# Expert counts kept per row and added by the ones matrix, and a PSUM copy placed ahead of two roundings

**Profile.** How to read it: one execution, slowest core, us unless ns; L and a number is a source line. 1 busy time by engine, 2 the same in 40 slices (tenths; PEclk the granted TensorE clock), 3 DMA queues, 4 the chain that set the end, 5 groups by cost and what they waited for, 6 DMA issues and landing times.

```text
span 1502.8 us, 31417 instructions
## 1 busy us (share of the span) xinstructions
PE 1480.0 (98%) x8994; PEld 1334.6 (89%) x8994; DVE 1122.5 (75%) x2770; ACT 959.1 (64%) x2414; POOL 1020.9 (68%) x1172
## 2 busy tenths in 40 slices
PE   8999999999999999999999999999999999999998
PEld 6889999898989899898989999898989999888898
DVE  6777777778687777878687777778687777776677
ACT  4666666666566675666566665656666666757665
POOL 4666676758676766758576776758576776747664
PEclk9999999999999999999999999999999999999999
DMA  8555110111011110111011110111011110105122
GB/s 157 95 98 99 58 42 25 45 44 32 33 47 41 47 41 23 44 44 36 29 46 41 47 41 23 44 44 40 28 43 41 47 41 27 42 25 167 47 61 97
DMA packets 62290, 77.79 MB, mean 52 GB/s; under 512 B 19424, under 2 KB 50384, under 8 KB 62240
## 3 DMA queue, kind: packets, MB, share of 16 engines
q1 hardware_dynamic: 60096, 73.01, 17.1%
q0 software_dynamic: 2144, 4.16, 0.9%
HBM read 63.24 MB, written 13.91 MB: 51 GB/s over the span
## 4 chain that ended last, share of the span: by engine, by line
PE 94%; POOL 1%; DMA 1%; DVE 1%; issue 1%; ACT 1%; SPq 0%; POOLq 0%; ACTq 0%; DVEq 0%
PE turned L738 19%; PE Ups L721 10%; PE Ups L723 10%; PE S L700 10%; PE Ups L722 10%; PE S L701 10%; PE S L702 10%; PE misc L765 4%; PE misc L753 4%; PE Ups L901 1%; PE turned L880 1%; PE S L870 1%; PE S L872 1%; PE S L871 1%; POOL probs L634 1%
## 5 line engine op out<-in xcount | busy, mean ns | idle before, releaser
L1021 ACT ACTIVATE probs<-S,small 128x500 f32<-128x500 f32 x672 | 449.9, 673 | 433.8 <-DVE small L1210 433.8
L634 POOL TENSOR_SCALAR probs<-probs,small 128x500 f32<-128x500 f32 x672 | 447.8, 683 | 369.9 <-DVE small L1195 352.2
L1183 DVE TENSOR_TENSOR pT_lo<-turned,pT_hi 125x512 fp32r<-125x512 f32 x672 | 450.7, 684 | 202.2 <-ACT pT_hi L1035 201.4
L1206 DVE TENSOR_REDUCE small<-S 128x1 f32<-128x500 f32 x672 | 450.7, 677 | 108.2 <-PE S L702 105.9
L1035 ACT ACTIVATE pT_hi<-turned 125x512 fp32r<-125x512 f32 x672 | 376.7, 601 | 44.1 <-PE turned L738 40.3
L738 PEld LDWEIGHTS turned<-ident,probs 128*125 128x125 f32 x2688 | 327.9, 187 | 15.9 <-POOL probs L634 3.0
L738 PE MATMUL turned<-ident,probs 128*125 128x128 f32 x2688 | 332.7, 273 | 3.4 <-DVE pT_lo L1183 2.3
L721 PE MATMUL Ups<-pT_hi,ctx_hi 125*128 125x512 f32 (+1 forms) x768 | 283.4, 369 | 1.8 <-issue 0.9
L700 PE MATMUL S<-ctxT_hi,A_hi 128*128 128x500 f32 x672 | 279.6, 416 | 2.2 <-POOL A_lo L460 1.8
L723 PE MATMUL Ups<-pT_hi,ctx_lo 125*128 125x512 f32 (+1 forms) x768 | 280.7, 366 | 0.0
L722 PE MATMUL Ups<-pT_lo,ctx_hi 125*128 125x512 f32 (+1 forms) x768 | 278.5, 363 | 0.0
(11 more groups left out here) (226 smaller groups left out, 1518.9 us busy)
## 6 DMA issues: line engine op xcount, KB each, us to landing
raw<-ctxT SPq DMA_DIRECT2D x32, 750.0 KB
raw<-ctx SPq DMA_DIRECT2D x32, 750.0 KB
x_by_rank<-template SPq DMA_DIRECT2D x14, 516.0 KB, 8.5
gu_raw<-guT SPq DMA_DIRECT2D x9, 352.0 KB, 5.8
xs<-x_by_rank SPq DMA_DIRECT2D x35, 65.0 KB, 1.9
d_raw<-dT SPq DMA_DIRECT2D x9, 192.0 KB, 5.8
y_back<-y_by_choice SPq DMA_DIRECT2D x6, 256.0 KB, 3.5
x_res<-x_tok SPq DMA_DIRECT2D x16, 56.0 KB, 7.0
```

The lines of the kernel that those rows point to most:

```text
L634: nc.gpsimd.tensor_scalar(pr[:, c], pr[:, c], rec_sum[:, n % 2:n % 2 + 1], 1.0, ALU.mult, ALU.mult).then_inc(norm_done, 1)
L1021: nc.scalar.activation(probs[n % 2][:, t * THIRD:t * THIRD + THIRD], S[:, t, 0:THIRD], ACT.Exp, bias=neg_max[:, n % 2:n % 2 + 1], accum_ou ...
L1183: nc.vector.tensor_tensor(pT_lo[half][:, c, r], turned[q][0:KP, :, :], pT_hi[half][:, c, r].bitcast(F32), ALU.subtract).then_inc(lo_done, 1)
L1206: nc.vector.tensor_reduce(part_max[:, t:t + 1], S[:, t, 0:THIRD], AX.X, ALU.max).then_inc(pmax_done, 1)
```

**Starting point.**

| what | value |
|---|---|
| time, median of 3 runs | 1504.05 us |
| the profiled execution: time, span | 1504.64 us, 1502.8 us |
| TensorE matmul busy | 1480.0 us (98%), 8994 instructions |
| TensorE weight loads | 1334.6 us (89%) |
| VectorE busy | 1122.5 us (75%) |
| ScalarE busy | 959.1 us (64%) |
| GpSimd busy | 1020.9 us (68%) |
| share of TensorE in the chain that ended last | 94% |
| granted TensorE clock, mean | 0.996 |

**Reference program.**

```python
# x (32, 56, 128), ctx (32, 1500, 128), 16 heads of 64, 8 experts, hidden 352
def xattn(x, context, Wq, Wk, Wv, Wo, bo):
    q, k, v = heads(x @ Wq.T), heads(context @ Wk.T), heads(context @ Wv.T)
    attn = softmax(einsum('bhid,bhjd->bhij', q, k) * 64 ** -0.5)
    return merge(einsum('bhij,bhjd->bhid', attn, v)) @ Wo.T + bo

def ffn(x, gate_w, expert_gate, expert_up, expert_down, shared...):
    probs = softmax(x @ gate_w.T)
    topw, topi = top_k(probs, 2)
    topw = topw / (topw.sum(-1) + 1e-20)
    # silu(x @ gate.T) * (x @ up.T) @ down.T for the shared expert, and for
    # every expert weighted by topw where topi chose it
    return shared + routed

x = x + xattn(layernorm(x), ctx, ...)
x = x + ffn(layernorm(x), ...)
```

**Change tried.** The running counts are no longer kept as one total per expert, the same in every row, but spread over the rows: `chosen_by` holds for each row how often that row's tokens chose each expert so far (started with 1792/112 = 16 per expert and row, which adds up over 112 rows to the old start of 1792). The rank sum adds them with the ones matrix in fp32r, where it added the old counts with the identity in fp32. The totals over the rows are made only for pairs 13 and 15, with two products in place of one, and VectorE copies them to `carry`. The consumers of the final counts wait for that copy. Separately, ScalarE's copy of the second half of the sums (`copy_U`) moves from the start of steps 5 and 12 to steps 4 and 11, between the third exponential and the roundings of the second and third group of transposes.

```diff
--- before.py
+++ after.py
@@ -115,7 +115,7 @@
             sb(st, "r_" + n, [PT, 1]) for n in ("half", "bits", "term", "rstd", "negmax", "sum", "rec", "place", "total", "norm"))
         r_exp, prob, best, rest = (sb(st, "r_" + n, [PT, E]) for n in ("exp", "prob", "best", "rest"))
         sel12, pick = sb(st, "sel12", [PT, 2, E]), sb(st, "pick", [PT, 2, E])
-        sel, logit_row = sb(st, "sel", [PT, E], F32R), sb(st, "logit_row", [PT, E])
+        sel, chosen_by, logit_row = sb(st, "sel", [PT, E], F32R), sb(st, "chosen_by", [PT, E], F32R), sb(st, "logit_row", [PT, E])
         small = sb(st, "small", [P, 14])
         part_max, neg_max, row_sum, rec_sum = small[:, 0:3], small[:, 3:5], small[:, 5:6], small[:, 6:8]
         part_sum = small[:, 8:14].rearrange("p (u t) -> p u t", u=2)
@@ -217,6 +217,7 @@
         norm_chain, route_chain = sem("norm_chain"), sem("route_chain")
         x2_ready, x2_turned, x2T_copied = sem("x2_ready"), sem("x2_turned"), sem("x2T_copied")
         x2T_kept, r_var_ready, r_rstd_ready, r_term_made, dve_held = sem("x2T_kept"), sem("r_var_ready"), sem("r_rstd_ready"), sem("r_term_made"), sem("dve_held")
+        totals_kept = sem("totals_kept")
         logit_kept, y_summed = sem("logit_kept"), sem("y_summed")
         logit_made, shift_ready, exp2_done, prob_ready, sel_ready = (
             sem("logit_made"), sem("shift_ready"), sem("exp2_done"), sem("prob_ready"), sem("sel_ready"))
@@ -493,7 +494,7 @@
             nc.gpsimd.memset(xw[:], 0.0).then_inc(tables_ready, 1)
             nc.gpsimd.iota(prefer[:], [[-1, E]], base=E, channel_multiplier=0,
                            allow_small_or_imprecise_dtypes=True).then_inc(tables_ready, 1)
-            nc.gpsimd.iota(carry[:], [[TOK, E]], base=0, channel_multiplier=0,
+            nc.gpsimd.iota(carry[:], [[TOK // PT, E]], base=0, channel_multiplier=0,
                            allow_small_or_imprecise_dtypes=True).then_inc(tables_ready, 1)
             split_T_hi(0, 0, 1)
             split_T_lo(0, 1)
@@ -781,11 +782,14 @@
                 pe.wait_ge(sel_ready, q + 1)
                 if isinstance(q, int) and q == 0:
                     pe.wait_ge(tables_ready, 6)
-                    pe.wait_ge(tri_rounded, 2)
+                    pe.wait_ge(tri_rounded, 3)
                 need(pe, counted, q)
                 nc.tensor.matmul(rank_bank, tri_r[:], sel[:], start=True, stop=False)
-                nc.tensor.matmul(rank_bank, ident[0:PT, 0:PT], carry[:], start=False, stop=True)
-                nc.tensor.matmul(total_bank, ones_r[:], sel[:], start=True, stop=True).then_inc(rank_made, 1)
+                mm = nc.tensor.matmul(rank_bank, ones_r[:], chosen_by[:], start=False, stop=True)
+                if isinstance(q, int) and q in (EARLY_PAIRS - 1, PAIRS - 1):
+                    nc.tensor.matmul(total_bank, ones_r[:], sel[:], start=True, stop=False)
+                    mm = nc.tensor.matmul(total_bank, ones_r[:], chosen_by[:], start=False, stop=True)
+                mm.then_inc(rank_made, 1)
 
             def products(n, bank, a, b, made):
 
@@ -996,11 +1000,6 @@
                     exponential2(k - 2)
                 if n == 4 and after_two(k):
                     probabilities(k - 2)
-                if n % TILES == 5:
-                    m = n - TILES
-                    if not (first(k) and m < 0):
-                        copy_U(k, m)
-
                 if beyond(k) and n == 0:
                     gu_round(0)
                     d_round(0)
@@ -1008,6 +1007,8 @@
                 exponentials(k, n, [0, 1])
                 round_hi(k, n, [0])
                 exponentials(k, n, [2])
+                if n % TILES == 4 and not (first(k) and n < TILES):
+                    copy_U(k, n - TILES)
                 round_hi(k, n, [1, 2])
 
             def exponentials(k, n, thirds):
@@ -1219,6 +1220,7 @@
                     dve.wait_ge(tables_ready, 6)
                     nc.vector.tensor_copy(tri_r[:], tri[:]).then_inc(tri_rounded, 1)
                     nc.vector.tensor_copy(ones_r[:], ones[:]).then_inc(tri_rounded, 1)
+                    nc.vector.tensor_copy(chosen_by[:], carry[:]).then_inc(tri_rounded, 1)
                 if not beyond(k):
                     beside(k, n, 3)
                 if beyond(k) and n == 0:
@@ -1429,7 +1431,9 @@
                                         ).then_inc(picked, 1)
 
             def count_up(q):
-                nc.vector.tensor_tensor(carry[:], total_bank, carry[:], ALU.add).then_inc(counted, 1)
+                if isinstance(q, int) and q in (EARLY_PAIRS - 1, PAIRS - 1):
+                    nc.vector.tensor_copy(carry[:], total_bank).then_inc(totals_kept, 1)
+                nc.vector.tensor_tensor(chosen_by[:], sel[:].bitcast(F32), chosen_by[:].bitcast(F32), ALU.add).then_inc(counted, 1)
 
             def slots(q):
                 dve.wait_ge(picked, q + 1)
@@ -1451,7 +1455,7 @@
                 nc.vector.tensor_scalar(r_rstd[:], r_term[:], 1.5, r_rstd[:, 0:1], ALU.add, ALU.mult).then_inc(r_rstd_ready, 1)
 
             def less_than_full():
-                dve.wait_ge(counted, EARLY_PAIRS)
+                dve.wait_ge(totals_kept, 1)
                 dve.wait_ge(ends_ready, 7)
                 nc.vector.tensor_scalar(counted_low[:], carry[0:SL, :], float(P - 1), None, ALU.subtract).then_inc(table_a, 1)
 
@@ -1501,7 +1505,7 @@
                                                op0=ALU.max, op1=ALU.min).then_inc(taken_ready, 1)
 
             def rest_steps():
-                dve.wait_ge(counted, PAIRS)
+                dve.wait_ge(totals_kept, 2)
                 nc.vector.tensor_tensor(above[:], carry[0:SL, :].unsqueeze(2).broadcast_to([SL, E, TQ]), steps_of[:],
                                         ALU.is_gt).then_inc(table_b, 1)
```

**Outcome.** The edit saved 0.53% of the run time.

The kernel after takes 1496.18 us (median of 5 runs, 1495.72 to 1497.41) against 1504.16 us before (5 runs): ratio 0.9947, 95% interval 0.9936 to 0.9959. That is 8.0 us less, where 2.9 us were predicted, and outside the predicted range.

The account below looks back on a forecast made before the run. It took TensorE's own queue as the bound. The rank sum's 14 x 0.205 = 2.9 us was the whole saving, the moved copy adding nothing, for a forecast of 1501.2 us, range 1499.3 to 1503.2.

Parts of the forecast that it names:

- The rank sum: TensorE's rank sum before the next scores: four records become two, 0.205 us saved in 14 of 16 pairs, 2.9 us.
- The moved copy should give nothing: ScalarE's copy of the sums, placed before two roundings, ends near 725.7 instead of 727.0; gain put at zero.
- both orders leave TensorE unwaited: At the product overwriting the copied bank, start 727.50: TensorE waits neither with the copy before nor after the roundings.
- the 0.5 us of step 5: Gap between the copy's end near 727.0 and the overwriting product's start at 727.50, taken as free of waiting.
- No idle time noted: TensorE's timeline rows: no idle shown before matmul groups, so only records in its own queue count; busy 1480.0 of 1502.8 us.
- The way to a slower time: Roundings pushed back 0.6 us delay freeing a bank in 32 steps, 0.15 us each: 5 us lost, 1506 us; slower 0.08.

**Why the prediction was wrong.**

**Main cause.** The kernel gained 8.0 us, and the larger part is a stall of TensorE that the moved copy removed and that the prediction had put at zero. In the kernel before, the first value product of a new sample in step 12 of each pair waited for ScalarE's copy out of the bank that it overwrites. With only the copy moved the kernel took 1497.96 us in place of 1503.87, and step 12 5.43 us in place of 5.75; summed over the trace of the kernel with both changes the stall is 4.8 us. The other way round, delaying the copy's end by 0.69 us (by cutting it into pieces) made that step 0.68 us longer.

**The rank sum: right.** The prediction was that four records become two at 0.10 us each, 0.205 us in 14 pairs, 2.9 us. Step 9 shrank by 0.20 us (5.85 to 5.65) in each of the 13 pairs whose rank sum lies between attention steps and makes no totals, 2.6 us. The rank sum of pair 14 lies in the last stage: from its first product to the product behind the sum it is 0.33 us in the kernel before (1380.80 to 1381.13) and 0.13 in the kernel after (1372.50 to 1372.63), another 0.20. That is 2.8 us in all. With the counts changed and the copy left in place the kernel was 3.0 us faster (1.7 to 4.5).

**"The moved copy should give nothing" and "both orders leave TensorE unwaited": wrong, the step that failed.** The prediction put this term of its sum at zero; the traces give 4.8 us. It rested on one of the two places where the copy runs in a pair. In step 5 the copy ended at 727.00 and the product started at 727.50, and that was read rightly: moving only this copy left the time the same (ratio 0.9998, 0.9987 to 1.0009). The other copy, in step 12, was not looked at, and the result of step 5 was carried over to it. The two steps differ in what stands ahead of them. Behind the transposes of step 4 TensorE still makes the projections for the next pair (1.04 us in the timeline at 724.58), and in that time ScalarE gets on with its roundings, which start at 725.05, 0.34 us before the scores of step 5 start at 725.39. Step 11 has no such projections: the roundings start 0.55 us after the scores of step 12 (769.68 and 769.13), 0.89 us later in their step. Only 0.47 of it reaches the copy, because in step 5 ScalarE puts its copy of the projections (start 726.00) between the roundings and the copy of the sums (start 726.42), 0.42 us. So the copy ends at 2.08 us into step 12, and at 1.61 into step 5.

The condition can be put in numbers of the trace. With nothing to wait for, the product starts 2.11 us into the step (766.71 less 764.60), and in pairs 2 to 14 it starts 0.26 us after the copy that it waits for. So the copy has to end by 1.85 us. In step 5 it ended at 1.61, 0.24 early; in step 12 at 2.08, 0.23 late. The lateness, and 0.09 to 0.10 us more to the second product after a wait (0.33 us between starts in place of 0.23 or 0.24), make the 0.32 us. In pairs 1 and 15 the copy of step 12 ends just as late, but the product follows it after 0.10 us and not 0.26, so that the step loses only 0.13 us; the last section comes back to this. The prediction also read the 0.5 us of step 5 as slack, when half of it was the way from the copy's end to the product.

**"No idle time noted": true of the rows, and wrong as a sign that nothing waits.** The prediction took it for a queue without waits, and the page too gave only 1.8 us of idle before the first of each three value products. The wait in step 12 was covered by the shown duration of the product before it, so TensorE counted as busy for it. The distance between starts (0.46 us, where scores products else follow at 0.23) told it, as did 8.9 us of idle in 18 times on the weight loads of these products, a row of the profile before; 17 of these waits, 7.6 us, are gone in the kernel after.

**The way to a slower time: not taken.** The prediction feared that roundings pushed back by 0.6 us would hold up the freeing of a bank, 5 us in all. With both copies ahead of the roundings the other eleven steps of a pair stay at 66.30 us within 0.01, and step 5 at 6.32.

**The sum from the traces.** Step 12 gave 0.30 us in pair 0, 0.13 in pair 1, 13 times 0.32 in pairs 2 to 14 and 0.13 in pair 15, and step 5 of pair 15, which has no projections either, 0.13: 4.8 us. Step 9 gave 2.6 us, and the rank sum of pair 14 0.2. That is 7.6 of the 8.6 us between the two profiled spans. Of the rest, 0.86 us lie in the first four steps, for which see the last section, and about 0.26 behind the start of the last attention step, whose cause was not sought; a single step of pair 2 goes the other way by 0.23, and some 0.1 us is spread over the others. The two pieces of the change measured apart agree with this: 5.7 us less with the copy alone moved, 3.0 with the counts alone changed.

**What to carry to other kernels.**

When a copy out of a bank is moved, check every place in the loop where it runs, not one: steps that look the same have other neighbours, and the slack of one place says nothing about the next. On an engine that looks fully busy, look for waits in the distance between starts and in the idle time of the weight loads, since a short wait hides under the shown duration of the product before it. The lengths of like steps set side by side (step 12 with 5.75 us for 9 value products of 512 columns, beside step 11 with 5.45 us for 12 of 384, the same 4608 columns) show such a stall before anything is changed.

**What was not expected of the hardware.**

The first four steps of pair 0 took 24.65 us in the profile before and 23.80 in that after, but 22.92 us with only the copy of step 5 moved, which changes nothing in these steps. So a difference of this size comes with the execution, and cannot be counted as a gain of the change. Part of it is TensorE's clock. The table by stretches, TensorE of the kernel before (stretch, length, TensorE busy and records, granted clock, share of DMA, GB/s):

```profile
38.40:41.00 2.60, 1.56 (x10) 0.76 0.62 169
41.00:43.20 2.20, 2.20 (x8) 0.51 0.33 128
43.20:47.00 3.80, 3.80 (x25) 1.00 0.75 164
```

and of the kernel with only the copy of step 5 moved:

```profile
38.40:41.00 2.60, 2.34 (x14) 1.00 0.47 131
41.00:43.20 2.20, 2.06 (x14) 1.00 0.30 86
```

In the kernel before, TensorE was at half clock (1.2 in place of 2.4 GHz) from about 40 to 43 us, and 8 of its records fall into the 2.2 us into which 14 fall in the other kernel. Just before, it had been idle for 1.04 us, waiting for VectorE in the transposes. The two kernels that show the same dip (0.50 in that stretch), with the copy moved alone and with the copy in pieces, have the same idle time of 1.04 us; the three without a dip idled 0.56, 0.66 and 0.89 us there. Two of these three, with the counts alone changed and with only the copy of step 5 moved, have a fall of the same length earlier instead, from 23.8 to 27.2 us (granted clock 0.63 from 23 to 26 us), behind 2.37 and 1.85 us in which TensorE waited for GpSimd ahead of the first scores. The Trainium skill ("TensorE: Matmul & The Clock Gate", section "What's actually happening") says that the clock's gate follows how busy the array has lately been; the six traces agree in direction, with the dip at 41 us in the three executions that idled longest there. That the idle time is its cause is not shown, as no run changed the idle time alone.

The other figure is the price of a wait. In step 12 of pair 0 and of pairs 2 to 14 the product starts 0.25 to 0.26 us after the end of the ScalarE copy that it waits for, and so it does with the copy cut into pieces. In pairs 1 and 15 it is 0.10 us, as in pair 1 of the kernel before (timeline of all engines), where the copy ends at 179.07:

```profile
178.59 0.48 ACT L1044 ACTIVATE U<-Ups 128x336 f32<-128x336 f32 x1
...
179.14 0.19 PEld L721 LDWEIGHTS Ups<-pT_hi,ctx_hi 125*128 125x128 f32 x1 [0.30 <-issue]
179.17 0.47 PE L721 MATMUL Ups<-pT_hi,ctx_hi 125*128 125x512 f32 x1
```

The trace shows a difference between the two. In pair 8 two more instructions of TensorE's sequencer stand between the copy's end at 771.21 and the weight load at 771.46, a wait at 771.25 and one of line 719 at 771.35, while in pair 1 the trace has none between 179.07 and 179.14. That they make up the 0.16 us is likely and was not tested. The second product comes 0.07 to 0.10 us later than without a wait in either case. So 0.26 us is the figure of this place in this program, and not one to be carried over as it stands.
